# Where the first three K projection blocks stand: between the last transposes, or behind the last Q block

## The diff under test

The three K blocks in the loop over tiles are taken out of it. All four K blocks now stand behind the last Q block. The number of instructions and their sizes stay the same.

```diff
--- before.py
+++ after.py
@@ -524,11 +524,10 @@
         p1_transpose(t - 1)
         if (t - 1) % 4 == 3 and t - 1 < 12:
             proj_fmajor_t4(WS0, bWS0, QT, bQT, AF.Silu, (t - 1) // 4)
-        if t - 1 >= 12:
-            proj_fmajor_t4(WS1, bWS1, KT, bKT, AF.Silu, t - 13)
     p1_transpose(NTILE - 1)
     proj_fmajor_t4(WS0, bWS0, QT, bQT, AF.Silu, 3)
-    proj_fmajor_t4(WS1, bWS1, KT, bKT, AF.Silu, 3)
+    for t4 in range(4):
+        proj_fmajor_t4(WS1, bWS1, KT, bKT, AF.Silu, t4)
 
     for _ in range(8):
         ws.cast()
```

## The program it belongs to

```python
xn = _layernorm(x, axis=-1)
# _L0_attn_ref, on xn
q = silu(xn @ Wq); k = silu(xn @ Wk); v = silu(xn @ Wv)
# lightning_attn: chunks of 128 rows, one after the other, per head
scores = jnp.einsum('bhid,bhjd->bhij', qi, ki) * mask
o = jnp.einsum('bhij,bhjd->bhid', scores, vi)
o = o + lam_q[:, :, None] * jnp.einsum('bhid,bhde->bhie', qi, kv)
kv = lam_c[:, None, None] * kv + jnp.einsum('bhid,bhie->bhde', ki * lam_k[:, :, None], vi)
...
o = (o - mu) * jax.lax.rsqrt(var + EPS) * gamma + beta
gate = jax.nn.sigmoid(xn @ Wg1 @ Wg2)
s = o * gate @ Wo
# _L0_ffn_ref, on xn
g = _silu(xn @ W.T + b + xn @ lilora_weight)
y = x + s * g
```

## Baseline

| What | Value |
|---|---|
| profiled execution: time, span of its slowest core | 750.88 us, 749.1 us |
| spans of the 8 cores | 739.8 to 749.1 us |
| PE (TensorE matmul) busy | 519.8 us, 69% of the span |
| DVE, ACT, POOL busy | 301.0, 226.4, 89.4 us |
| Q and K blocks, L450 | 512 matmuls, 118.2 us busy, 16.0 us idle before them, for ACT's copy at L509 |
| transposes of x tiles, L503 | 128 matmuls, 72.2 us idle before them, 48.2 us of it for DVE's normalised tile (L492) |
| V blocks, L552 | 256 matmuls, 57.4 us busy, 2.8 us idle for the cast at L416 |

### Its profile

The page is one execution under the profiler, slowest core; times in us unless marked ns, Lnnn a source line. Parts: engine busy times, 40 slices in busy tenths (PEclk is TensorE's granted clock), DMA queues, the critical chain, the costliest instruction groups (busy, mean ns, idle before and its releaser), DMA issues.

```text
span 749.1 us, 8463 instructions; the slowest of 8 cores (739.8 to 749.1 us)
## 1 busy us (share of the span) xinstructions
PE 519.8 (69%) x2678; PEld 248.1 (33%) x2678; DVE 301.0 (40%) x627; ACT 226.4 (30%) x425; POOL 89.4 (12%) x76
## 2 busy tenths in 40 slices
PE   0118282999989993566666665899967668677773
PEld 0003131444434441344444451144433323232321
DVE  1260606020022001455555556300007777777774
ACT  1134444475323331233333331843330110111110
POOL 0000000000002000444444431000000000000000
PEclk9999595999999997555666666589987786867776
DMA  8871300000067994100000002320001313323323
GB/s 244 278 254 56 112 28 29 0 1 1 1 200 166 175 179 153 49 1 1 2 1 0 1 1 68 113 85 1 0 1 28 55 30 57 53 32 56 49 36 57
DMA packets 14049, 49.73 MB, mean 66 GB/s; under 512 B 3728, under 2 KB 3729, under 8 KB 13878
## 3 DMA queue, kind: packets, MB, share of 16 engines
q0 software_dynamic: 2448, 16.78, 13.5%
q1 hardware_dynamic: 9254, 24.02, 9.9%
q10 hardware_dynamic: 2304, 8.39, 3.7%
HBM read 40.79 MB, written 16.78 MB: 77 GB/s over the span
## 4 chain that ended last, share of the span: by engine, by line
PE 43%; DVE 22%; ACT 10%; issue 10%; another core or an unknown queue 7%; DMA 6%; DVEq 1%; SPq 1%; ACTq 0%; POOL 0%; POOLq 0%
PE pb L450 15%; PE pb L844 8%; PE pb L960 3%; DVE CC L946 2%; DVE SAB L627 2%; PE pb L676 2%; DVE CC L940 2%; PE pb L831 2%; PE pb L552 2%; PE pb L683 2%; PE pb L663 2%; ACT XNTM L474 2%; DVE CCo L946 2%; DMA LUPF<-lup 2%
## 5 line engine op out<-in xcount | busy, mean ns | idle before, releaser
L450 PE MATMUL pb<-XNT,WS 128*128 128x512 bf16 x512 | 118.2, 394 | 16.0 <-ACT XNT L509 16.0
L450 PEld LDWEIGHTS pb<-XNT,WS 128*128 128x128 bf16 x512 | 51.3, 101 | 80.6 <-issue 25.9
L663 PE MATMUL pb<-SAB,VO 128*128 128x256 bf16 x128 | 30.3, 354 | 55.1 <-DVE SAB L633 31.6
L503 PE MATMUL pb<-IDB,XNTM 128*128 128x128 bf16 x128 | 13.7, 273 | 72.2 <-DVE XNTM L492 48.2
L416 DVE CAST WS<-LAND 128x1024 bf16<-128x1024 f32 x16 | 13.5, 846 | 119.2 <-DMA LAND<-w 53.8
L844 PE MATMUL pb<-WS,XNT 128*128 128x512 bf16 x256 | 60.1, 390 | 0.0
L552 PE MATMUL pb<-WS,XNT 128*128 128x512 bf16 x256 | 57.4, 387 | 2.8 <-DVE WS L416 2.8
L699 ACT ACTIVATE VO<-pb 64x256 bf16<-64x256 f32 x64 | 24.2, 377 | 107.4 <-PE pb L683 104.5
L689 POOL TENSOR_TENSOR KVBD<-KVBD,LAMCB 128x512 bf16<-128x512 bf16 x32 | 36.8, 1151 | 139.4 <-DVE KVBD L715 66.7
L960 PE MATMUL pb<-WS,CCo 128*128 128x512 bf16 x128 | 46.6, 535 | 5.2 <-DVE CCo L946 4.8
L960 PE MATMUL pb<-WS,CC 128*128 128x512 bf16 x128 | 47.6, 545 | 3.2 <-DVE CC L946 2.7
(11 more groups left out here) (101 smaller groups left out, 769.4 us busy)
## 6 DMA issues: line engine op xcount, KB each, us to landing
y<-SGT POOLq DMA_DIRECT2D x16, 512.0 KB, 5.2
XV<-x ACTq DMA_DIRECT2D x12, 512.0 KB, 13.1
XTS<-x ACTq DMA_DIRECT2D x4, 512.0 KB, 7.7
LANDK<-wq SPq DMA_DIRECT2D x4, 512.0 KB, 9.4
LANDK<-wk SPq DMA_DIRECT2D x4, 512.0 KB, 4.8
LAND<-wv SPq DMA_DIRECT2D x4, 512.0 KB, 4.2
LANDB<-wv SPq DMA_DIRECT2D x4, 512.0 KB, 5.0
LAND<-w SPq DMA_DIRECT2D x4, 512.0 KB, 4.5
```

The lines of the kernel that those rows point to most:

```text
L450: p.pe(lambda e, k=k, oc=oc, t4=t4, bank=bank, wten=wten: e.matmul(PB[bank][:], wten[:, k * 1024 + oc * 128:k * 1024 + (oc + 1) * 128], XN ...
L503: p.pe(lambda e, f=f, xn=xn, bank=bank: e.matmul(pbh(bank)[:, f * 128:(f + 1) * 128], xn[:, f * 128:(f + 1) * 128], IDB[:], start=(f == 0) ...
L663: p.pe(lambda e, pp=pp, c=c, ob=ob, ocol=ocol, w=w, i=i: e.matmul(PB[ob][:, ocol:ocol + 256], VO[:, c * 1024 + pp * 128:c * 1024 + (pp + 1 ...
```

## Expected

TensorE was taken as the bound where the change acts. V starts 16 us later, but V's saved waits and the earlier copy let the recurrence start 5 us earlier: 745 us from 750.9, range 738 to 757.

## Timing with the edit

New time over old: 0.9959, so close to no change.

The changed kernel took 747.35 us (median of 24 runs) beside 750.88 us for the kernel before (median of 23). The ratio is 0.9959, with a 95% interval of 0.995 to 0.9968: 3.1 us faster, small but clear of the noise. A few runs in which some cores were granted a lower clock took some per cent longer (three of the 23 before, none of the 24 after, three of ten and one of five in the last two experiments); the ratio and the 3.1 us leave them out, and so does every time of the experiments. The profiled execution has spans of 739.4 to 744.5 us over the 8 cores, where before they were 739.8 to 749.1 us.

What follows compares the result with a forecast made beforehand.

Steps and rivals of the forecast that it cites:

- The transposes with no K blocks between them: Before Q block 3, without filler: each further tile costs 4.6 us; Q block 3 starts at 162.9 instead of 190.9.
- The slower clock behind the gap: First block after TensorE's idle time, at a lower granted clock: 16.3 us instead of 13.98, 2.3 us more.
- V without its waits: V and the gate: earlier casts save 2.8 us of waits, about 2 us of slow matmuls; they take 62.6 us.
- The copy: x-to-y copy, issued 44 us after Q block 3 starts: 28 us earlier, lands near 262 us; mask in by about 280.
- The start of the recurrence: First masked scores, after V and the gate: at about 297.2 us, 5 us earlier; the rest unchanged.
- The way to the other side: Loads behind the copy stay blocked past V's end or clock stays low through blocks: 766 us; over 2% slower 0.06.

Runs made afterwards that it cites:

- the last two experiments: Changed kernel with the x-to-y copy held until the mask landed: 746.57 us; changed kernel with the copy held until V's first tile was through: 753.5 us.

## Afterwards

### Why the prediction was right

The main cause: the change by itself costs 13.3 us and takes away a wait that cost more. In the kernel before, a large copy from x to y was issued just ahead of the last weight loads and the mask, so the recurrence waited until 302.3 us while TensorE had been ready since 285.7: 16.6 us. With the K blocks moved, Wq's buffer is free earlier, so the casts of Wv into it and the small gate loads are done earlier, and the copy, queued behind them, starts at 209 instead of 235 us, under the K blocks. That this is what paid is shown by undoing it alone: with the moved blocks and the copy held back to 238 us, the kernel took 753.5 us, beside 747.35 for the changed kernel and 748.6 for the kernel before (above the latter because the copy went out some 3 us later than there). And that the moved blocks are a loss is shown by taking the copy out of the way in both orders: with the copy held until the mask had landed, the old order took 733.3 us and the new one 746.6 us.

Point by point:

- The transposes with no K blocks between them. The forecast, taken from an earlier stretch of the trace without such filler, was that each further tile comes 4.6 us after the last and that the last Q block starts at 162.9 us; it was 4.64 us (152.17, 156.81, 161.44 us) and 163.72 us. This step held.
- The slower clock behind the gap. Forecast was one slow beginning of 2.3 us, as the first block after an earlier wait had shown (16.3 us instead of 13.98; the clock was granted at 0.50 for its first 4.7 us). It was 3.0 us on the five blocks, at 0.50 for 5.9 us, and the transposes in the gap took 3.3 instead of 2.4 us. V started 17.2 us later (forecast: 16). The parts are 12.5 us idle, 0.9 us slower transposes and 3.0 us slower matmuls, 16.4 us; the two cores compared had entered the stretch 0.4 us apart, and 0.4 us is not assigned.
- V without its waits. Forecast was 62.6 us for V and the first gate product; it was 62.4 us (235.7 to 298.1 us), 5 us less than on the slowest core before. Those 5 us were a trait of that core: from V's first matmul to the gate product the kernel before took 60.1 us there and 59.6 us on one other core, but 55.7 to 57.5 us on the remaining six, and the changed kernel takes 55.3 to 55.4 us on all. The mean saving was 2.1 us.
- The copy. Forecast was that it is issued 44 us after the last Q block starts and lands near 262 us, with the mask in by 280 us; it was 45.5 us, about 264 us and 281.5 us. This was the step that decided the sign: TensorE's own delay less V's saving was a loss of 12 us, and only the 16.6 us for which TensorE had stood still before the recurrence turned it round.
- The start of the recurrence. Forecast was 297.2 us, 5.1 us earlier; it was 298.66, 3.7 us earlier, and the kernel was 3.1 us faster where 5.9 had been forecast. Between the slowest cores the term that was mis-sized is the delay of V: 17.2 us instead of 16. Another 0.8 us is that the sum gives 745.8 us and 745 was forecast. The rest is that the forecast followed one core, on which the copy ended late and V had the most to give back. Over the eight cores the gate product began 14.6 us later (274.8 to 289.4 us on average), where the forecast had 11.3 us, and the recurrence started 2.2 us earlier on average. The direction therefore rests on a small difference between two large terms, which was forecast at about twice its size.
- The way to the other side. It was that the loads stay blocked past V's end, with 766 us. With the copy held back to 238 us they did stay blocked past V's end (289.4 us), but only until the copy landed some 4 us later, and the time was 753.5 us.

### What to carry to other kernels

A wait that one stage shows may absorb a loss made in an earlier one. Here 13.3 us were given away on TensorE's path and a wait of some 17 us hid it: before work is moved, look at what the next stage waits for, and remove that wait first. Holding the copy until the mask had landed was worth 15.4 us in the old order, and with that done the moved blocks would have been seen at once as the loss that they are. In this kernel a bulk transfer that is not needed soon belonged behind the small loads that are, even though it goes out on another engine's queue. And a forecast made from one core's waits should be held against the other cores, whose waits can be smaller.

### What the runs showed of the hardware

A large copy in HBM on one queue nearly stopped the loads of another here. The queues of the kernel before in 250 to 260 us, in the middle of the copy (packets, MB, time of the packets as a share of 16 engines; q0 is the copy's queue, q1 that of the loads). In a window this short the share can pass 100%; over 241 to 285 us it is 90.9% for q0 and 4.7% for q1.

```profile
q0 software_dynamic: 32, 2.10, 125.6%
q1 hardware_dynamic: 32, 0.13, 7.2%
```

And for the stretch from 235 to 290 us, the packets of the copy, and the copies and loads issued in it with their time to landing:

```profile
q0 software_dynamic: 144, 8.39, 86.4%
LAND<-w SPq DMA_DIRECT2D x1, 512.0 KB, 51.7
LANDB<-w SPq DMA_DIRECT2D x1, 512.0 KB, 52.4
y<-x POOLq DMA_DIRECT2D x1, 55.0
```

Both queues moved 32 packets, but the copy's hold 2.10 MB / 32 = 66 KB and the loads' 0.13 MB / 32 = 4 KB: turn for turn, the copy got 16 times the bytes. Over 241 to 285 us the counts were 109 and 93. A load that takes 4.5 us as the median of these weight loads took 52. The Trainium skill ("DMA: Bandwidth & Descriptors", section "Queues, rings and completion order") says that each DMA engine goes round between the queues that have work, one packet at a time; the equal packet counts agree with that. The same page of the Trainium skill (section "SWDGE vs HWDGE vs iDMA") gives packets of preferably at most 4,096 bytes; the loads' packets fit this, and the copy's were 16 times as large, so here the measurement decides. The turns also account for the delay, by an estimate from these rows: the copy's 144 packets are 9 for each of 16 engines, so in its 55.0 us a turn came about every 6.1 us, and a load of 512 KB is 128 packets of 4 KB, 8 for each engine if they are spread evenly: 8 x 6.1 = 49 us, beside 51.7 us measured. Whether smaller packets in the copy would free the loads was not tried.

TensorE's clock paid for the gap a second time. After 17.1 us in which it was busy for 3.3 us, the first 5.9 us of matmuls were granted 0.50 (1.2 GHz) and what followed 1.00, and the cost was 3.0 us on the blocks and 0.9 us on the transposes in the gap, beside 12.5 us of idle time.
